# Mixture of experts routed in four groups, each group's rows scattered beside the routing of the next

## The diff under test

The routing runs in four groups of four batches. A group's rows go to blocks of 128 that are handed to an expert as it fills them, so a group's places don't depend on later groups. GpSimd scatters a group as soon as its places are there, straight from SBUF: all 16 batches of tokens stay in one buffer, and the places are neither written out nor read back, for the scatter and for the gather. ScalarE writes the turned tokens directly where the shared experts read them. The loops of the scatter, the gather, the logits and the loads of tokens are unrolled. The ties among six experts are settled by a match-and-replace operation in place of running sums. In the linear attention, ScalarE issues the fetch of the next phase's weights ahead of its own first work.

```diff
-            for tensors in prefetch:
-                tensors.load(sp)
...
+            for tensors in prefetch:
+                tensors.load(act)
...
-            sp.wait_ge(s_placed, 2)
-            sp.dma_start(places.rearrange("b p k -> p b k"), place[:]).then_inc(s_out_places, 16)
+            sp.wait_ge(s_experts, 1)
...
-            def token_rows(b, i):
-                wait(sp, s_spread[i], landed(b - RING, i, TOP_K, RING))
-                sp.dma_start(xs[:, i, :], tokens(x_in, b)).then_inc(s_xs[i], 16)
-                sp.dma_start(at[:, i, :], places_of(b)).then_inc(s_xs[i], 16)
-
-            pipeline(sp, [(0, token_rows)], body=RING)
...
-            def places_again(b, i):
-                wait(sp, s_got[i], landed(b - DEEP, i, TOP_K, DEEP))
-                sp.dma_start(at[:, i, :], places_of(b)).then_inc(s_at[i], 16)
-
-            pipeline(sp, [(0, places_again)], body=DEEP)
...
-            def spread(b, i):
-                pool.wait_ge(s_xs[i], landed(b, i, 2, RING))
-
-                take_waits(b)
+            for i in range(DEEP):
+                pool.wait_ge(s_x[i], 16 * B // DEEP)
+            for b in range(B):
+                if b % GB == 0:
+                    pool.wait_ge(s_placed, b // GB + 1)
+                    take_waits(b // GB)
                 for k in range(TOP_K):
-                    pool.indirect_dma_start(rows, bass.IndirectOffsetOnAxis(ap=at[:, i, k:k + 1], axis=0), xs[:, i, :], None).then_inc(s_spread[i], 16)
-
-            pipeline(pool, [(0, spread)], body=RING)
+                    pool.indirect_dma_start(rows, bass.IndirectOffsetOnAxis(ap=place[:, b, k:k + 1], axis=0), x[:, b, :], None).then_inc(s_spread[b % DEEP], 16)
...
+            for q in range(NG):
+                pe.wait_ge(s_chosen, q + 1)
+                nc.tensor.matmul(pG[q % 2][:, 0:GW], upto[:], chosen[:, q % 2, :], start=True, stop=True).then_inc(s_before, 1)
+                nc.tensor.matmul(pU[q % 2][:, 0:GW], ones[:], chosen[:, q % 2, :], start=True, stop=True).then_inc(s_before, 1)
+            pe.wait_ge(s_placed, NG)
...
+            def scored(q):
+                dve.wait_ge(s_exp, GB * (q + 1))
+                step(V.tensor_scalar(ra[:], minus[:, q * GW:(q + 1) * GW], 1.0, None, ALU.add))
+                step(V.reciprocal(rb[:], ra[:]))
+                step(V.tensor_tensor(per_expert(ra[:]), per_expert(rb[:]), of_all(bias[:]), ALU.add))
+                step(V.tensor_reduce(gmax[:].rearrange("p b g -> p (b g)"), per_group(ra), AX.X, ALU.max))
+                mine, other = gmax[:].unsqueeze(3).to_broadcast([P, GB, GROUPS, GROUPS]), gmax[:].unsqueeze(2).to_broadcast([P, GB, GROUPS, GROUPS])
+                step(V.tensor_tensor(pairs(rb), other, mine, ALU.is_gt), V.tensor_tensor(pairs(rc), other, mine, ALU.is_equal))
+                step(V.tensor_tensor(pairs(rc), pairs(rc), lower[:].unsqueeze(1).to_broadcast([P, GB, GROUPS, GROUPS]), ALU.mult))
+                step(V.tensor_tensor(rb[:], rb[:], rc[:], ALU.add))
+                step(V.tensor_reduce(grank[:], pairs(rb), AX.X, ALU.add))
+                step(V.tensor_scalar(gmask[:], grank[:], float(TOP_GROUPS), None, ALU.is_lt))
+                step(V.tensor_tensor(per_group(rb), per_group(ra), gmask[:].rearrange("p b g -> p (b g)").unsqueeze(2).to_broadcast([P, GB * GROUPS, E // GROUPS]),
+                                     ALU.mult))
+                step(*(V.max(top8[:, j, :], rb[:, j * E:(j + 1) * E]) for j in range(GB)))
+                step(V.tensor_copy(marks[:, :, 0:TOP_K], top8[:, :, 0:TOP_K]))
+                step(*(V.match_replace(rc[:, j * E:(j + 1) * E], marks[:, j, :], rb[:, j * E:(j + 1) * E], 3e38) for j in range(GB)))
+                wait(dve, s_before, 2 * (q - 1))
+                V.tensor_tensor(chosen[:, q % 2, :], rc[:], rb[:], ALU.not_equal).then_inc(s_chosen, 1)
...
+            def placed(q):
+                mine, rank, number = slice(q * GW, (q + 1) * GW), pG[q % 2][:, 0:GW], per_expert(pU[q % 2][:, 0:GW])
+                old, new, end = full[:, q % 2, :], full[:, (q + 1) % 2, :], ends[:, q % 2, :]
+                if q > 0:
+                    step(V.tensor_copy(upto_batch[:, 0, :], upto_batch[:, GB, :]))
+                dve.wait_ge(s_before, 2 * q + 2)
+                for j in range(GB):
+                    step(V.tensor_tensor(upto_batch[:, j + 1, :], number[:, j, :], upto_batch[:, j, :], ALU.add))
+                step(V.tensor_scalar(new, upto_batch[:, GB, :], P / 2 - 0.5, 1.0 / P, ALU.add, ALU.mult), V.tensor_tensor(per_expert(rc[:]), per_expert(rank), upto_batch[:, 0:GB, :], ALU.add))
+                step(V.tensor_scalar(new, new, MAGIC, None, ALU.add), V.tensor_tensor(per_expert(re[:]), per_expert(rc[:]), of_all(old), ALU.is_gt))
+                step(V.tensor_scalar(new, new, MAGIC, float(P), ALU.subtract, ALU.mult), V.scalar_tensor_tensor(shift[:], current[:], float(P), old, ALU.add, ALU.subtract))
+                step(V.tensor_tensor(fresh[:], new, old, ALU.subtract), V.tensor_tensor(per_expert(rc[:]), per_expert(rc[:]), of_all(shift[:]), ALU.add))
+                step(V.tensor_tensor_scan(end, unit[:], fresh[:], ends[:, (q + 1) % 2, E - 1:E] if q else 0.0, ALU.mult, ALU.add))
+                step(V.tensor_tensor(first[:], end, fresh[:], ALU.subtract))
+                step(V.scalar_tensor_tensor(jump[:], first[:], float(P), current[:], ALU.subtract, ALU.subtract))
+                step(V.tensor_tensor(per_expert(re[:]), per_expert(re[:]), of_all(jump[:]), ALU.mult))
+                step(V.tensor_tensor(rc[:], rc[:], re[:], ALU.add))
+                step(V.tensor_tensor(row_of[:, mine], rc[:], chosen[:, q % 2, :], ALU.mult))
+                step(*(V.max(row8[:, GB * q + j, :], row_of[:, (GB * q + j) * E:(GB * q + j + 1) * E]) for j in range(GB)))
+                V.tensor_scalar(place[:, GB * q:GB * q + GB, :], row8[:, GB * q:GB * q + GB, :], 1.0, 0.0, ALU.subtract, ALU.max).then_inc(s_placed, 1)
...
+            for q in range(NG):
+                scored(q)
+                placed(q)
```

More of the change, by code:

```diff
@@ L2103, with moe_ffn_1 @@
 DEEP = 4
-def moe_ffn_1(nc, x_in, x_out, w, rows, results, places, experts):
+def moe_ffn_1(nc, x_in, x_out, w, rows, results, experts):
     with ExitStack() as ctx:
@@ L2119, in moe_ffn_1 @@
         upto, ones, tile_at = ph.sb("upto", [P, P], BF16), ph.sb("ones", [P, P], BF16), ph.sb("tile_at", [P, 2])
[L2120 to L2127, removed]
+        acc, xT, x = ph.sb("acc", [P, B, D]), ph.sb("xT", [P, KC, B * S]), ph.sb("x", [P, B, D])
+        GB = 4
+        GW, NG = GB * E, B // GB
+        minus, share, row_of = (ph.sb(n, [P, B * E]) for n in ("minus", "share", "row_of"))
+        ra, rb, rc, rd, re = (ph.sb(n, [P, GW]) for n in ("ra", "rb", "rc", "rd", "re"))
+        wa, wb, wc = (ph.sb(n, [P, B * E]) for n in ("wa", "wb", "wc"))
+        chosen = ph.sb("chosen", [P, 2, GW], BF16)
+        gmax, grank, gmask = (ph.sb(n, [P, GB, GROUPS]) for n in ("gmax", "grank", "gmask"))
+        top8, marks, total, rtotal = (ph.sb(n, [P, GB, c]) for n, c in (("top8", 8), ("marks", 8), ("total", 1), ("rtotal", 1)))
         row8, place, weight = ph.sb("row8", [P, B, 8]), ph.sb("place", [P, B, 8], U32), ph.sb("weight", [P, B, 8])
-        na, nb, tiles, first = (ph.sb(n, [P, E]) for n in ("na", "nb", "tiles", "first"))
+        upto_batch, full, ends = ph.sb("upto_batch", [P, GB + 1, E]), ph.sb("full", [P, 2, E]), ph.sb("ends", [P, 2, E])
+        fresh, first, shift, jump, current, opened, moved = (ph.sb(n, [P, E]) for n in ("fresh", "first", "shift", "jump", "current", "opened", "moved"))
+        unit, row_at, expert_sum = ph.sb("unit", [P, E]), ph.sb("row_at", [P, 2]), ph.sb("expert_sum", [P, 2])
         before, of_tile, expert = ph.sb("before", [P, 2, E]), ph.sb("of_tile", [P, 2]), ph.sb("expert", [P, 2], U32)
         expert_row = ph.sb("expert_row", [1, NT], U32)
-        xs, at = ph.sb("xs", [P, RING, D]), ph.sb("at", [P, RING, 8], U32)
         we = ph.sb("we", [P, RING, WG + WD])
@@ L2140, in moe_ffn_1 @@
         pG, pU, pD = ([ph.bank(f"{n}{i}") for i in range(c)] for n, c in (("pG", 2), ("pU", 2), ("pD", 4)))
-        s_c, s_acc0, s_x, s_w, s_stored = ph.sem("constants"), ph.sem("acc0"), ph.sems("x", DEEP), ph.sems("shared"), ph.sems("stored", DEEP)
-        s_turned, s_xt, s_xT, s_logits, s_exp = (ph.sem(n) for n in ("turned", "xt", "xT", "logits", "exp"))
-        s_spare, s_ones, s_route, s_chosen, s_before, s_placed, s_out_places, s_row = (ph.sem(n) for n in ("spare", "ones", "route", "chosen", "before", "placed", "out_places", "row"))
+        s_c, s_x, s_w, s_stored = ph.sem("constants"), ph.sems("x", DEEP), ph.sems("shared"), ph.sems("stored", DEEP)
+        s_turned, s_xT, s_logits, s_exp = (ph.sem(n) for n in ("turned", "xT", "logits", "exp"))
+        s_spare, s_ones, s_route, s_chosen, s_before, s_placed, s_experts, s_out, s_row = (ph.sem(n) for n in ("spare", "ones", "route", "chosen", "before", "placed", "experts", "out", "row"))
```

(157 more changed lines are left out.)

25 lines of the change are left out of this document (4 added, 21 removed).

## What the kernel has to compute

```python
scores = jax.nn.sigmoid(x @ gate_w.T) + gate_bias            # 64 experts, 8 groups
group_scores = scores.reshape(T, G, E // G).max(axis=-1)
_, sel_groups = lax.top_k(group_scores, TG)                   # 4 groups
masked_scores = scores * mask
topk_w, topk_i = lax.top_k(masked_scores, K)                  # 6 experts
topk_w = topk_w / (topk_w.sum(axis=-1, keepdims=True) + 1e-08)
shared = jax.nn.silu(x @ sg_w.T) * (x @ su_w.T) @ sd_w.T
h = jax.nn.silu(jnp.einsum('th,eih->eti', x, eg_w)) * jnp.einsum('th,eih->eti', x, eu_w)
routed = jnp.einsum('eti,ehi,te->th', h, ed_w, comb)
out = layernorm(x + shared + routed)
```

## Where the time went without the edit

| what | value |
|---|---|
| median of three runs | 2211.03 us |
| profiled execution, its span | 2207.02 us, 2205.2 us |
| busy: PE, DVE, ACT, POOL | 71%, 55%, 29%, 28% |
| scatter, L2220, 96 indirect transfers | 93.4 us busy, 973 ns each |
| gather, L2231, 96 indirect transfers | 94.6 us busy, 986 ns each |
| expert tiles, L2305, 1280 matmuls | 171.1 us busy, 277 ns each |

### One profiled run, no edit

The page is one execution under the profiler, slowest core; times in us unless marked ns, Lnnn a source line. Parts: engine busy times, 40 slices in busy tenths (PEclk is TensorE's granted clock), DMA queues, the critical chain, the costliest instruction groups (busy, mean ns, idle before and its releaser), DMA issues. The chain is left out here.

```text
span 2205.2 us, 45007 instructions
## 1 busy us (share of the span) xinstructions
PE 1563.0 (71%) x15309; PEld 1258.3 (57%) x15309; DVE 1211.5 (55%) x2866; ACT 638.8 (29%) x1537; POOL 621.4 (28%) x598
## 2 busy tenths in 40 slices
PE   4367599999979945769966999997353089999000
PEld 3243277777667732347746999997321078899000
DVE  6954457667646668945543555555665033333254
ACT  1033254555423314546631222221100023333000
POOL 0033112122111131001015656563017700000674
PEclk9688799999989977779987999999567589999555
DMA  1310122121211224611120000000213299999332
GB/s 48 103 30 10 37 59 58 52 65 43 67 52 49 68 102 177 248 61 37 39 65 17 13 11 14 10 12 10 95 47 118 102 342 380 381 401 388 103 111 69
DMA packets 156140, 225.72 MB, mean 102 GB/s; under 512 B 30641, under 2 KB 123410, under 8 KB 152338
## 3 DMA queue, kind: packets, MB, share of 16 engines
q1 hardware_dynamic: 108946, 165.40, 22.1%
q10 hardware_dynamic: 37888, 33.96, 4.5%
q0 software_dynamic: 9216, 25.18, 3.6%
HBM read 156.87 MB, written 67.60 MB: 102 GB/s over the span
## 5 line engine op out<-in xcount | busy, mean ns | idle before, releaser
L1903 POOL TENSOR_TENSOR xa_bands<-xa_band,xa_mine 128x1548 f32<-128x1548 f32 x64 | 202.8, 3198 | 4.1 <-PE xa_pS L1961 3.9
L2481 DVE COPY moe_xgT<-moe_pG 128x256 f32<-128x256 f32 x160 | 67.8, 424 | 245.5 <-PE moe_pG L2295 245.5
L1961 PEld LDWEIGHTS xa_pS<-xa_kept,xa_bands 128*128 128x128 f32 x1536 | 182.9, 193 | 4.7 <-DVE xa_kept L2052 0.7
L1961 PE MATMUL xa_pS<-xa_kept,xa_bands 128*128 128x128 f32 x1536 | 183.3, 276 | 0.4 <-DVE xa_kept L2052 0.4
L2305 PE MATMUL moe_pU<-moe_xgT,moe_we 128*128 128x128 f32 x1280 | 171.1, 277 | 0.2 <-DVE moe_xgT L2481 0.2
L2305 PEld LDWEIGHTS moe_pU<-moe_xgT,moe_we 128*128 128x128 f32 x1280 | 157.2, 193 | 0.7 <-DMA moe_we<-L_ffn_experts 0.6
L2013 ACT ACTIVATE xa_prob<-xa_pS,xa_negmax 128x128 f32<-128x128 f32 x256 | 73.2, 369 | 256.1 <-DVE xa_negmax L2061 256.1
L2295 PE MATMUL moe_pG<-moe_ident,moe_xg 128*128 128x128 f32 x320 | 62.3, 277 | 102.2 <-DMA moe_xg<-rows 101.9
L2337 ACT ACTIVATE moe_g<-moe_pU 128x128 f32<-128x128 f32 x160 | 44.4, 278 | 288.3 <-PE moe_pU L2305 288.3
L2213 POOL TENSOR_TENSOR moe_spare<-moe_ln_one 128x1 f32<-128x1 f32 x32 | 7.2, 224 | 377.7 <-DMA results<-moe_yg 282.0
L2295 PEld LDWEIGHTS moe_pG<-moe_ident,moe_xg 128*128 128x128 f32 x320 | 44.2, 142 | 121.5 <-issue 103.0
(11 more groups left out here) (523 smaller groups left out, 3980.5 us busy)
## 6 DMA issues: line engine op xcount, KB each, us to landing
moe_we<-L_ffn_experts SPq DMA_DIRECT2D x162, 384.0 KB, 5.8
rows<-ff_zeros SPq DMA_DIRECT2D x16, 1280.0 KB, 5.1
moe_xg<-rows SPq DMA_DIRECT2D x80, 256.0 KB, 5.2
results<-moe_yg ACTq DMA_DIRECT2D x80, 256.0 KB, 6.3
sa_rank<-ranks SPq DMA_DIRECT2D x16, 768.0 KB, 5.1
xa_x<-x SPq DMA_DIRECT2D x32, 128.0 KB, 2.0
x<-xa_xo ACTq DMA_DIRECT2D x32, 128.0 KB, 1.7
rk_x<-x SPq DMA_DIRECT2D x8, 256.0 KB, 2.7
```

The costliest lines, as they stand in the source:

```text
L1903: nc.gpsimd.tensor_tensor(bands[:, g, :, :].rearrange("p a (m r) -> p a m r", r=3), band[:].rearrange("p (m r) -> p m r", r=3).unsqueeze(1 ...
L1961: mm = nc.tensor.matmul(pS[g % 2][:, t * P:(t + 1) * P], bands[:, g, 3 * t + c, 0:P], kept[:, g, t, c:c + S], start=False, stop=t == TILES ...
L2481: V.tensor_copy(xgT[:, i % 2, :, :].rearrange("p c t -> p (c t)"), pG[i % 2][:, 0:D]).then_inc(s_xgT, 1)
```

## Measured

Run time went down by 3.4%.

The changed kernel takes 2134.86 us (median of four runs, 2127.04 to 2142.12) against 2211.01 us: ratio 0.9664, 95% interval 0.9617 to 0.971. In a later set of runs it took 2140.75 us against 2202.05 us: 0.9703 (0.9676 to 0.9731). The profiled execution took 2127.04 us, its span is 2125.2 us.

The account below looks back on a forecast made before the run. The prediction took a serial chain (routing, places, scatter, experts, gather) as the bound, with the scatter bound by GpSimd's issue. 2211 - 66 - 2 + 4 = 2147, and 2 less for TensorE: 2145 us, 80% range 2128 to 2163 us.

Parts of the forecast that it names:

- 66 for the overlap: Scatter start to expert stage: scattering after a quarter of the routing moves the experts by 64 to 68 us, summed as 66.
- 2 for reads that fall away in the gather: Gather stage: the removed reads of places may give 2 us.
- 4 us more for the prefetch: Linear attention: prefetch ahead of ScalarE's first work delays the start up to 9 us, gives back about 5 at the end.
- 2 us less for a TensorE that idles less: TensorE, no stage named: less idling takes a further 2 us off the total.
- the main term: Expert stage, and the gather stage with it: starts 64 to 68 us earlier, entered in the sum as 66 us.
- the way to the other side: Scatter: VectorE's work beside it stretches it 60%, to 197 us; with the prefetch's loss, about 2220 us; slower given 0.02.
- The start of the first group: Routing: first group's exponentials near 1555 us, its scatter near 1572 us, 68 us earlier than before.
- Just in time: Before the experts: shared experts and weights of the sums end near 1695 us, about when GpSimd's last scatter issue falls.

## Review

### Why the prediction was right, and where one step was not

**The main cause, as predicted.** The kernel is faster because the first scatter starts after a quarter of the routing, so that GpSimd's 123 us of scatter run beside the rest of it. From the end of the cross attention to the first scatter it was 101.0 us and is 38.3 us, 62.7 us less. With the scatter held until all groups were routed, and nothing else changed, 52.1 of these came back and the kernel took 2185.8 us. The other 10.6 are the row numbers (places) that no longer go to memory and back: from places to scatter it was 13.3 us and is 1.2 us, 12.1 less, while all four groups together take 1.4 us more than the single pass did (from the same normalisation to the last places, 89.2 against 87.7 us). With the routing changed and the weight prefetch left where it was, the kernel took 2136.9 and 2137.1 us against 2201.8 and 2202.1: 65 us, where the forecast had 66 for the overlap and 2 for reads that fall away in the gather (that stage went from 158.0 to 157.4 us).

**How near the total came, and why.** The forecast of 2145 us was 66 and 2 us less, 4 us more for the prefetch, and 2 us less for a TensorE that idles less, taken from 2211 us. The first profiles of the two kernels differ by 80.0 us (spans of 2205.2 and 2125.2 us): 62.7 in the stretch to the first scatter, 10.4 in the two attention stages, where the forecast had a loss, 3.5 in the expert stage, and the rest in pieces under 3 us. So the main term is right to 3 us, and the kernel came out 10 us under the forecast by other terms. The gain of the medians was 76.2 us in those runs and 61.3 us in the later ones, where the kernel before took 2202.1 us and not 2211.0: that the forecast total fits as closely is in part luck.

**The scatter beside VectorE.** The forecast allowed 4 us, and as the way to the other side 60%, for VectorE's work slowing the scatter. It took 122.7 us beside the routing and 123.4 us before: nothing. Held back behind the routing it took 121.8 us, so about 1 us is lost to the routing beside it. The stage was, as said, bound by GpSimd's own issue: one transfer starts 1.27 us after the other in both.

**The start of the first group.** The forecast put the first scatter 68 us earlier than before; measured against the end of the stage ahead it is 62.7. VectorE stood idle for 4.95 us after the first group's scores: its choice was ready at 1551.3 us, but TensorE makes the logits of all 16 batches, until 1556.6 us, before it counts the first group's tokens. The dependence of one group on the others was overlooked on TensorE, where the program's order, not the data, makes it. No run counts the first group earlier, so that the 5 us would be gained is not shown.

**Just in time.** The weights of the sums were forecast to be ready near 1695 us, about when the experts start. They were ready at 1683.8 us and the first expert's matmuls ran at 1694.0, after TensorE had waited 34.1 us for their rows; the shared experts, forecast for 1695 us as well, had thus ended near 1660. So nothing new came onto the path.

**The step that failed: the prefetch as a loss of 4 us.** This is the fetch of the cross attention's weights and of its table of taps, moved to ScalarE's queue at the start of the linear attention. The forecast counted 9 us for ScalarE's late start and 5 us given back at the stage's end. Both are there: ScalarE starts 10.3 us later, and the end of the linear attention comes 5.1 us sooner after its last normalisation (8.3 to 3.3 us). But the count stopped at the next stage's first load. Its first work waited 14.8 us more, for the table of taps to land, and the move ends that wait: the cross attention went from 381.8 to 367.9 us, and the two attention stages together lost 7.5 to 9.9 us in each of three pairs of profiles with the move and without. In the totals it is not seen: 2140.8 us with the move and 2137.1 us without, on one chip, and 0.9983 (0.996 to 1.0006) for the move alone. In the profiles the expert stage hides it. Without the move it took 280 to 284 us in all four profiles; with it, 280.2 and 281.8 us in two and 290.6 and 293.8 us in two. In the short stages TensorE is busy throughout, in the long ones it waits for rows (134.2 us busy in a window of 140 us, and 370 GB/s moved in place of 397), and the changed kernel shows both lengths. Of nine runs of the changed kernel three took 2127 to 2130.1 us and six 2138.6 to 2142.1; with the prefetch back on SyncE's queue, seven of nine took 2134 to 2139.1 and two more than 2146. Whether the move makes the long stage likelier or these are chance is open, nine runs don't tell.

**Why the table was late.** Two of the three loads of the table of taps have 43 rows and ran over one DMA engine: 6.2% of sixteen engines busy, 26 GB/s. The Trainium skill, DMA: Bandwidth & Descriptors, section on why a DMA increments its semaphore by 16 and not by 1, says that a transfer is spread over the largest number of engines up to 16 that divides the slowest dimension of both its sides; 43 is prime, which by that rule gives one. The traces agree: with the same loads cut in 42 rows and one row, issued at the same late place, the wait was gone and the kernel took 2121.2 us, 15.7 us less than with the uncut loads there. The 5 us at the end of the linear attention went with it: its last stores landed 1.7 us after their issue, and 7.4 us beside the uncut loads. So it is the shape of its loads that made the table late: issued as late, they are there in time when cut.

### What to carry to other kernels

When a stage that only issues transfers waits for all of a computation, hand the computation out in groups: the gain is the work of the groups after the first, as long as one group's issue (31 us here) is longer than one group's computation (18 us), and as long as no other engine computes all groups before it serves the first. Here three groups of 17.6 us stood behind the first, and holding the scatter back cost 52.1 us; the conditions themselves were not varied. Where weights are late for a stage, read how many DMA engines their transfers use before moving them to another queue: cutting 43 rows into 42 and 1 brought 15.7 us, and moving them brought nothing that the total shows. Follow a prefetch to the first instruction that uses it, not to the stage's first load.

### What the runs showed of the hardware that was not expected

- A load of 43 rows of 9 KB used one DMA engine at 26 GB/s, while 15 stood idle. The queue behind two such loads was held: the three loads of the table took 7.8 us to issue, 6.4 us of it the third, which has 42 rows; the five cut ones took 3.4 us, none over 0.93 us. And stores on another queue landed in 7.4 us beside them, in 1.7 us beside the cut ones.
- With the DMA engines fully busy, the same program moved 370 GB/s in one run and 397 in another, in the middle of a stage of 105 MB, with full granted clock in both. At 397 GB/s TensorE never waited for rows, at 370 it did, and the stage took 293.8 us in place of 280.2. Why the rate differs, no run shows.
- 96 indirect transfers took 122.7 us beside VectorE's routing and 121.8 us behind it: GpSimd's issue, 1.27 us each, hardly noticed the neighbour.
